# Routed experts in 21 tiles of 128 slots instead of 28 tiles in blocks of 256

**Trace summary.** How to read it: one execution, slowest core, us unless ns; L and a number is a source line. 1 busy time by engine, 2 the same in 40 slices (tenths; PEclk the granted TensorE clock), 3 DMA queues, 4 the chain that set the end, 5 groups by cost and what they waited for, 6 DMA issues and landing times. The chain is left out here.

```text
span 997.2 us, 15387 instructions
## 1 busy us (share of the span) xinstructions
PE 913.5 (92%) x4749; PEld 778.9 (78%) x4749; DVE 590.4 (59%) x1134; ACT 457.0 (46%) x864; POOL 361.8 (36%) x446
## 2 busy tenths in 40 slices
PE   4999997999999999999999879988998999999970
PEld 3778875788888888888888668867886899999960
DVE  6787833766666666666667353431722676676624
ACT  2642242565656565656567441221200565665620
POOL 3657733434353535353533100016363212112105
PEclk9999999999999999999999999999999999999995
DMA  6144455121212121212002474421021676677517
GB/s 245 64 170 138 148 185 130 36 71 52 73 51 74 49 74 49 74 49 74 18 19 70 136 218 113 161 97 55 1 91 29 235 271 242 246 252 254 175 52 221
DMA packets 71819, 118.69 MB, mean 119 GB/s; under 512 B 30688, under 2 KB 45600, under 8 KB 68320
## 3 DMA queue, kind: packets, MB, share of 16 engines
q1 hardware_dynamic: 64816, 74.04, 23.5%
q0 software_dynamic: 5952, 42.28, 12.5%
q10 hardware_dynamic: 1008, 1.84, 0.5%
HBM read 88.68 MB, written 29.46 MB: 118 GB/s over the span
## 5 line engine op out<-in xcount | busy, mean ns | idle before, releaser
L747 POOL TENSOR_SCALAR probs<-probs,row_inv 112x487 f32<-112x487 f32 x128 | 86.6, 689 | 180.3 <-DVE row_inv L881 180.3
L817 ACT ACTIVATE probs<-bank,neg_bias,rq 112x487 f32<-112x487 f32 x128 | 97.0, 758 | 59.3 <-DVE neg_bias L895 58.0
L794 ACT ACTIVATE p_t_hi<-bank 125x448 fp32r<-125x448 f32 x128 | 69.6, 544 | 50.5 <-PE bank L969 50.4
L871 DVE TENSOR_TENSOR p_t_lo<-bank,p_t_hi 125x448 fp32r<-125x448 f32 x128 | 79.3, 620 | 17.2 <-ACT p_t_hi L794 16.1
L887 DVE TENSOR_REDUCE row_max<-bank 112x1 f32<-112x487 f32 x128 | 83.9, 655 | 4.2 <-PE bank L997 3.5
L180 PE MATMUL bank<-wctx_hi,ctx_t_hi 128*125 128x512 f32 x192 | 79.7, 415 | 1.4 <-PEq L268 0.9
L969 PE MATMUL bank<-ident,probs 112*125 112x112 f32 x512 | 77.0, 273 | 0.0
L969 PEld LDWEIGHTS bank<-ident,probs 112*125 112x125 f32 x512 | 73.0, 188 | 4.6
L180 PE MATMUL bank<-expert_hi,xg_t_hi 128*128 128x352 f32 x224 | 75.2, 336 | 1.5 <-DVE xg_t_lo L1751 1.4
L181 PE MATMUL bank<-wctx_lo,ctx_t_hi 128*125 128x512 f32 x192 | 76.2, 397 | 0.0
L182 PE MATMUL bank<-wctx_hi,ctx_t_lo 128*125 128x512 f32 x192 | 75.9, 396 | 0.0
(11 more groups left out here) (230 smaller groups left out, 2347.7 us busy)
## 6 DMA issues: line engine op xcount, KB each, us to landing
wraw<-in_wqkv SPq DMA_DIRECT2D x8, 1024.0 KB, 5.1
q_roped<-q_out SPq DMA_DIRECT2D x28, 256.0 KB, 2.0
q_tok<-q_roped SPq DMA_DIRECT2D x8, 896.0 KB, 5.6
attn_t<-o_t SPq DMA_DIRECT2D x32, 224.0 KB, 2.4
expert_rows<-y_rows SPq DMA_DIRECT2D x28, 256.0 KB, 5.9
ctx_raw<-in_ctxt SPq DMA_DIRECT2D x8, 750.0 KB, 4.7
expert_raw<-attn_t SPq DMA_DIRECT2D x3, 1024.0 KB, 6.1
up_raw<-in_sw SPq DMA_DIRECT2D x5, 512.0 KB, 5.8
```

The costliest lines, as they stand in the source:

```text
L747: nc.gpsimd.tensor_scalar(p[:, 0:NKEY], p[:, 0:NKEY], ri[:, col:col + 1], 1.0, ALU.mult, ALU.mult).then_inc(normed, 1)
L794: nc.scalar.activation(pT[g % 2][0][:, :, h * L:(h + 1) * L], pbank[h % 2][0:CR, 0:NKT * L].rearrange("r (t l) -> r t l", t=NKT), ACT.Copy ...
L817: nc.scalar.activation(Pm[(g % 2) * REP + h][:, 0:NKEY], sbank[h % 2][0:L, 0:NKEY], ACT.Exp, bias=nb[:, col:col + 1], scale=c["rq"][:, bas ...
L871: nc.vector.tensor_tensor(pT[g % 2][1][:, :, h * L:(h + 1) * L], pbank[h % 2][0:CR, 0:NKT * L].rearrange("r (t l) -> r t l", t=NKT), f32(p ...
```

**Old kernel.**

| | before |
|---|---|
| time, median of 3 | 998.65 us |
| the profiled execution's span | 997.2 us |
| TensorE busy | 913.5 us (92%) |
| VectorE busy | 590.4 us (59%) |
| ScalarE busy | 457.0 us (46%) |
| GpSimd busy | 361.8 us (36%) |
| first turning of routed rows (TensorE) | 770.1 us |
| last output store of a tile begins / first gather back begins | 968.2 / 971.0 us |

**Reference program.**

```python
logits = jnp.einsum('td,ed->te', X, gate_w)
scores = jax.nn.sigmoid(logits)
_, idx = jax.lax.top_k(scores + router_bias[None, :], K)       # K = 2
w = jnp.take_along_axis(scores, idx, axis=1)
w = w / jnp.clip(jnp.sum(w, axis=-1, keepdims=True), 1e-12)
gate_full = jnp.zeros((T, E)).at[jnp.arange(T)[:, None], idx].set(w)
h1 = jnp.einsum('td,edh->eth', X, W1)                           # 512 -> 352
h3 = jnp.einsum('td,edh->eth', X, W3)
y = jnp.einsum('eth,ehd->etd', jax.nn.silu(h1) * h3, W2)        # 352 -> 512
out = jnp.einsum('etd,te->td', y, gate_full) + shared(X)
```

**Patch.** Blocks become one tile of 128 slots; 21 are enough in the worst case. The tiles are walked alternately from two halves of the block list (0, 11, 1, 12, ...), so that each of the two buffers sees consecutive blocks. When the block two steps earlier has the same expert, the index is raised by 8192, out of bounds, and the gather leaves the buffer as it is. The splitting is still done for every tile, in two pieces of 1408 values (up) and two of 768 (down), of which the second down remainder is computed on GpSimd. Up and down weights have buffers, gathers and semaphores of their own. The loops over blocks are unrolled, and all indices are converted at once.

```diff
-SLOTS = 256
+SLOTS = 128
 NBLK = (NT * TOPK + E * (SLOTS - 1)) // SLOTS
-TILES = SLOTS // 128
-NTILE = NBLK * TILES
+NEVEN = (NBLK + 1) // 2
+EU, ED = KT * EW1, EJ * DM
+EW = EU + ED
+NO_LOAD = 8192.0
+def block_at(i):
+    return i // 2 + (i % 2) * NEVEN
...
+def gather_weights(nc, dst, src, routed, i):
+    return nc.gpsimd.indirect_dma_start(dst, None, src, bass.IndirectOffsetOnAxis(ap=routed["widx"][:, i:i + 1], axis=0),
+                                        bounds_check=E * 128 - 1, oob_is_err=False)
+def gather_rows(nc, dst, src, routed, i):
+    t = block_at(i)
+    return nc.gpsimd.indirect_dma_start(dst, None, src, bass.IndirectOffsetOnAxis(ap=routed["xidx"][:, t:t + 1], axis=0))
...
# router, VectorE
-                    V.tensor_copy(routed["widx"][0][:], routed["wrow"][:, 0:1]).then_inc(wset, 1)
+                    then(V.tensor_tensor(held[:], ex[:, 2:], ex[:, :NBLK - 2], ALU.is_equal))
+                    then(V.scalar_tensor_tensor(out=routed["wrow"][:, 2:], in0=held[:], scalar=NO_LOAD, in1=routed["wrow"][:, 2:],
+                                                op0=ALU.mult, op1=ALU.add))
+                    V.tensor_copy(routed["widx"][:], routed["wrow"][:]).then_inc(wset, 1)
...
# GpSimd
+                def load_up(i):
+                    if i >= 2:
+                        pool.wait_ge(up_lo, 2 * (i - 1))
+                    gather_weights(nc, raw[i % 2][:, 0:EU], io["wup"], routed, i).then_inc(up_in[i % 2], 16)
+                def load_down(i):
+                    if i >= 2:
+                        pool.wait_ge(down_lo, i - 1)
+                        pool.wait_ge(down_lo2, i - 1)
+                    gather_weights(nc, raw_down(i % 2), io["wdown"], routed, i).then_inc(down_in[i % 2], 16)
...
+                load_up(1)
+                load_down(1)
+                for i in range(NBLK):
+                    par = i % 2
+                    if i + 2 < NBLK:
+                        load_up(i + 2)
+                        pool.wait_ge(xt, i + 1)
+                        gather_rows(nc, xg[par][:], scratch["x2"], routed, i + 2).then_inc(x_in[par], 16)
+                    pool.wait_ge(down_hi, 2 * i + 2)
+                    cols = down_cols(1)
+                    nc.gpsimd.tensor_tensor(wdl[par][:, cols], raw_down(par)[:, cols], f32(wdh[par][:, cols]), ALU.subtract).then_inc(down_lo2, 1)
+                    if i + 2 < NBLK:
+                        load_down(i + 2)
...
# ScalarE
+                for i in range(NBLK):
+                    if i >= 2:
+                        y_copy(i - 2)
+                    if i + 1 < NBLK:
+                        up_split(i + 1, 0)
+                    act.wait_ge(h1_done, i + 1)
+                    if i:
+                        act.wait_ge(u_set, i)
+                    nc.scalar.activation(sil[:], h1b[i % 2][:, 0:INTER], ACT.Silu).then_inc(silu_s, 1)
+                    if i:
+                        u_hi(i - 1)
+                    if i + 1 < NBLK:
+                        up_split(i + 1, 1)
+                        x_hi(i + 1)
+                    down_split(i)
...
# VectorE
+                for i in range(NBLK):
+                    if i:
+                        down_rest(i - 1)
+                    if i + 1 < NBLK:
+                        up_rest(i + 1, 0)
+                    if i:
+                        u_lo(i - 1)
+                    dve.wait_ge(silu_s, i + 1)
+                    dve.wait_ge(h3_done, i + 1)
...
+                    if i + 1 < NBLK:
+                        x_lo(i + 1)
+                        up_rest(i + 1, 1)
```

More of the change, by code:

```diff
@@ L77, in constants @@
         "c_before": np.triu(np.ones((128, 128), np.float32), 1),
-        "c_block": np.ascontiguousarray(np.broadcast_to(np.arange(NBLK, dtype=np.float32), (128, NBLK))),
+        "c_block": np.ascontiguousarray(np.broadcast_to(np.array([block_at(i) for i in range(NBLK)], np.float32), (128, NBLK))),
         "c_row": np.arange(128, dtype=np.float32).reshape(128, 1),
@@ L153, in build @@
             "w0": const_sb("expert_raw0", [128, EW]),
-            "table": const_sb("slots", [128, NTILE, 2]),
+            "table": const_sb("slots", [128, NBLK, 2]),
             "wrow": const_sb("weight_rows", [128, NBLK]),
-            "widx": [const_sb(f"weight_index{i}", [128, 1], I32) for i in range(2)],
-            "xidx": [const_sb(f"token_index{i}", [128, 1], I32) for i in range(2)],
+            "widx": const_sb("weight_index", [128, NBLK], I32),
+            "xidx": const_sb("token_index", [128, NBLK], I32),
             "slot": const_sb("slot_of", [128, TOPK, NTT], I32),
             "xg": [const_sb(f"x_rows{i}", [128, DM]) for i in range(2)],
-            "w_in": [ctx.enter_context(nc.semaphore(f"expert_in{i}")) for i in range(2)],
+            "up_in": [ctx.enter_context(nc.semaphore(f"expert_up_in{i}")) for i in range(2)],
+            "down_in": [ctx.enter_context(nc.semaphore(f"expert_down_in{i}")) for i in range(2)],
             "x_in": [ctx.enter_context(nc.semaphore(f"rows_in{i}")) for i in range(2)],
@@ L1284, in shared_pair @@
         blk, row, ex = sb("block_index", [128, NBLK]), sb("row_index", [128, 1]), sb("block_expert", [128, NBLK])
+        held = sb("held_over", [128, NBLK - 2])
         pay, pos = sb("payload", [128, TOPK, NTT, 2]), sb("positions", [128, TOPK, NTT])
-        zeros = sb("empty_slots", [128, NTILE * 2])
+        zeros = sb("empty_slots", [128, NBLK * 2])
         NSMALL = 6 + NTT
@@ L1346, in _ @@
                         pool.wait_ge(wset, 1)
-                        nc.gpsimd.indirect_dma_start(routed["w0"][:], None, io["wex"],
-                                                     bass.IndirectOffsetOnAxis(ap=routed["widx"][0][:], axis=0)).then_inc(routed["w_in"][0], 16)
+                        gather_weights(nc, routed["w0"][:, 0:EU], io["wup"], routed, 0).then_inc(routed["up_in"][0], 16)
+                        gather_weights(nc, routed["w0"][:, EU:], io["wdown"], routed, 0).then_inc(routed["down_in"][0], 16)
                     for s in range(2):
@@ L1511, in _ @@
                         dve.wait_ge(table_in, 16)
-                        for i in range(2):
-                            V.tensor_copy(routed["xidx"][i][:], routed["table"][:, i, 0:1]).then_inc(xset, 1)
+                        V.tensor_copy(routed["xidx"][:], routed["table"][:, :, 0]).then_inc(xset, 1)
             @block.tensor
@@ L1575, in _ @@
                     mm.then_inc(d_done, 1)
[L1578 to L1586, removed]
 def experts(nc, io, scratch, out, banks, c, x1, routed):
@@ L1601, in experts @@
         waited = sem("waited")
-        assert NBLK % 2 == 0 and TILES == 2
-        CUTS = [kt * EW1 for kt in range(KT + 1)] + [KT * EW1 + DM * EJ // 2, EW]
-        NP = len(CUTS) - 1
+        UHALF, DHALF = EU // 2, ED // 2
         raw = [routed["w0"], sb("expert_raw1", [128, EW])]
-        wh = [sb(f"expert_hi{i}", [128, EW], F32R) for i in range(2)]
-        wl = [sb(f"expert_lo{i}", [128, EW], F32R) for i in range(2)]
+        wuh = [sb(f"expert_up_hi{i}", [128, EU], F32R) for i in range(2)]
+        wul = [sb(f"expert_up_lo{i}", [128, EU], F32R) for i in range(2)]
+        wdh = [sb(f"expert_down_hi{i}", [128, ED], F32R) for i in range(2)]
+        wdl = [sb(f"expert_down_lo{i}", [128, ED], F32R) for i in range(2)]
         xg, table = routed["xg"], routed["table"]
@@ L1617, in experts @@
         ob = [sb(f"out{i}", [128, DM]) for i in range(2)]
-        w_in, x_in = routed["w_in"], routed["x_in"]
-        widx_set, xidx_set, whi, wlo = sem("weight_idx"), sem("token_idx"), sem("expert_his"), sem("expert_los")
+        up_in, down_in, x_in = routed["up_in"], routed["down_in"], routed["x_in"]
+        up_hi, up_lo, down_hi, down_lo, down_lo2 = (sem(n) for n in (
+            "expert_up_his", "expert_up_los", "expert_down_his", "expert_down_los", "expert_down_los2"))
         xt, xhi, xlo = sem("x_turned"), sem("xg_his"), sem("xg_los")
@@ L1627, in experts, with up_cols, down_cols, raw_down @@
         h1b, h3b, yb, xtb, utb = banks[0:2], banks[2:4], banks[4:6], banks[6], banks[7]
-        def gather(dst, src, index):
-            return nc.gpsimd.indirect_dma_start(dst, None, src, bass.IndirectOffsetOnAxis(ap=index, axis=0))
+        def up_cols(p):
+            return slice(p * UHALF, (p + 1) * UHALF)
+        def down_cols(p):
+            return slice(p * DHALF, (p + 1) * DHALF)
+        def raw_down(par):
+            return raw[par][:, EU:]
         with nc.Block() as block:
@@ L1634, in _ @@
             def _(sp):
[L1635 to L1641, removed]
+                for i in range(NBLK):
+                    sp.wait_ge(y_read, i + 1)
+                    sp.dma_start(scratch["y"][block_at(i) * 128:(block_at(i) + 1) * 128, :], ys[i % 2][:]).then_inc(y_out[i % 2], 16)
                 for t in range(NTT):
@@ L1649, in _ @@
             def _(pool):
[L1650 to L1667, removed]
@@ L1672, in _ @@
                 for i in range(2):
```

(210 more changed lines are left out.)

8 lines of the change are left out of this document (2 added, 6 removed).

**Effect.** New time over old: 0.9824, so faster.

The kernel takes 981.77 us (median; 978.47 to 984.15) against 999.69 us before on the same chip (the median with one run more than in the table ahead): a ratio of 0.9824, 95% interval 0.9802 to 0.9846. It is 18 us faster, where the seven tiles that went were worth 7 x 6.78 = 47.

A forecast was written before the change was run, and what follows sets the result against it. TensorE was taken to bound the expert stage at 6.78 us a tile. 998.65 - 47 (seven tiles) + 7 (ScalarE's order) + 9 (fresh gathers) + 4 (first tile) = 972, lowered to 968 us for partly hidden stalls, range 954 to 986.

The forecast's parts named there:

- TensorE limits the stage, seven tiles are worth 47 us: Expert stage: TensorE is the limit at 6.78 us a tile; removing seven of 28 tiles saves 47 us.
- ScalarE and VectorE come to 6.2 and 6.1 us a tile and barely fit; ScalarE's order makes it 7.1; 7 us given back: Expert tiles: doubled splitting barely fits under 6.78 us; ScalarE's in-order wait makes about 7.1, giving back 21 x 0.3 = 7 us.
- VectorE's operations keep their durations beside GpSimd: Weight splitting: VectorE's 6.1 us a tile counted 1.60 us per 1408-wide piece and one 768-wide piece, the other on GpSimd.
- Six fresh weight gathers cost 1.5 us each, 9 us: Expert stage: most gathers are skipped; some six fresh ones add 1.5 us each, 9 us in all.
- The first tile waits 4 us longer: Start of the expert stage: the second block's up weights are split ahead of the first tile's first SiLU, adding 4 us.
- Sum: Whole kernel: 998.65 - 47 + 7 + 9 + 4 = 972 us, lowered to 968.
- stalls that might hide: Expert stage: the added stalls may partly hide, so the forecast went from 972 to 968 us.
- If skipping failed, a tile would take 10.7 us and the kernel 1034: Weight gathers: few skipped, 2.23 MB weights and 0.52 MB rows a tile at 256 GB/s; about 1034 us; chance of slower 0.04.
- The other half of that rival: Weight gathers: skipped ones cost like real ones, 10.7 us a tile, about 1034 us; chance of slower 0.04.

**Why the prediction was right in direction and 14 us too low.**

The main cause of the outcome: the seven tiles that went saved 7 x 6.78 = 47 us, and about 30 of it was given back in the expert stage, most of that to GpSimd. Its in-order list had to issue two weight gathers for each tile even where they move nothing, and it had taken over half of a subtraction that it can't do while VectorE does its own. With the skipped gathers not issued the kernel took 965.01 us instead of 981.77, with the subtraction put back on VectorE 973.87, and with both 957.07: 16.8 and 7.9 us alone, 24.7 together. With both the time for each tile fell from 7.55 to 6.85 us, and TensorE was busy 15.00 of 15 us. Between the first tile and the first gather back the traces of the two kernels differ by 22.2 us; 1.5 of it lie in the first two tiles, where traces of the same work differ as much. With GpSimd relieved by both edits some 7.5 of the 30 us are left, 4.1 of them after the last tile's rows are turned, where fresh weights still come late.

The time lies inside the stated range of 954 to 986 us, but that is partly luck: the main loss had no term in the sum, and the range was wide enough to hold it.

Below, the turning of a tile's token rows, which TensorE does once for each tile, marks where a tile begins.

Point by point:

- *TensorE limits the stage, seven tiles are worth 47 us.* Right as a term: once GpSimd was relieved, the plain tiles ran at 6.85 us.
- *ScalarE and VectorE come to 6.2 and 6.1 us a tile and barely fit; ScalarE's order makes it 7.1; 7 us given back.* This step failed in its reason and in its size. ScalarE's durations were right (1.38 us for a 1408-wide piece), and its order costs almost nothing: with GpSimd relieved the kernel does the same splits in the same order in 6.85 us a tile. (21 x 0.3 is also 6.3 and not 7.) GpSimd was left out of the sum. It had 9.60 us of work in 50 before and 40.02 after. The time for a tile became 7.55 us, and over the 14 tiles of the plain stretches this cost 11.3 us (between the turnings of the token rows of tiles 2 and 5, 8 and 16, 16 and 19 lay 21.73, 60.39 and 24.07 us, less 14 x 6.78).
- *VectorE's operations keep their durations beside GpSimd.* Taken for granted in the 6.1 us, and wrong. Two-input subtractions from SBUF on the two engines exclude each other: with the skipped gathers not issued a 768-wide one took 2.59 us on VectorE (mean) while GpSimd ran its own, and 0.95 us with GpSimd's gone.
- *Six fresh weight gathers cost 1.5 us each, 9 us.* The term was mis-sized, in number and in price. Two after the first pair, at tiles 6 and 20, cost 7.7 and 7.4 us (three tiles around tile 6 took 28.00 us less 3 x 6.78; the last two, up to the first gather back, took 10.01 + 20.59 us, less 6.78 and the 16.47 that the end took before), 15.0 us. With these two gathers skipped as well, and their weights left out, the kernel was 13 us faster. At tile 6 it wasn't bandwidth but GpSimd's lateness: the gather went out 1.6 us after the turning of tile 5's rows, and with GpSimd relieved, 2.6 us before it, the three tiles took 20.84 us, 0.3 more than plain ones. At tile 20 the gather, issued just as early, took 8.8 us to land instead of 6.6, and the end took 20.57 us against 16.47 before: 4.1 us stayed, from a cause that is open.
- *The first tile waits 4 us longer.* Near: the first two tiles took 18.28 us against 15.02, 3.3 us. In the trace where only the two later gathers were skipped as well, and the start was the same, they took 16.71 us, 1.7 more than before; so the term is 1.7 to 3.3.
- *Sum.* 998.65 - 47.5 + 11.3 + 15.0 + 3.3 = 981. The prediction had 7 + 9 + 4 = 20 where 30 came, and then took off another 4 us for stalls that might hide; they did not.
- *If skipping failed, a tile would take 10.7 us and the kernel 1034.* Right in kind: with nothing skipped it took 1014.08 us in one run, slower than before, at 9.73 us a tile; the traffic averaged 283 GB/s in the middle of the stage and not 256. The other half of that rival, a skipped gather that costs like a real one, came true on GpSimd's queue (0.99 us for either) and not in the traffic, which fell from 256 to 74 GB/s.

The exclusion agrees with the Trainium skill, SBUF — State Buffer, section "Who interferes with whom": a VectorE instruction with two SBUF inputs contends with a GpSimd instruction that reads SBUF, and the later one blocks until the first is done. The trace agrees: a 768-wide subtraction on VectorE took 2.61 us beside a GpSimd subtraction that ended 0.8 us before it, and 0.95 without one.

**What to carry to other kernels.**

When work is moved to an idle engine, or bought with more instructions on its queue, add up that engine's list for one period as well, issue gaps and waits included: here it was four entries and 7.3 us against TensorE's 6.78. An instruction that "does nothing" at run time still takes its place in an in-order list, with its waits, and delays the useful one behind it. Don't count on VectorE and GpSimd to subtract side by side when both read two operands from SBUF; here one engine alone was faster (973.87 against 981.77 us, and 957.07 against 965.01 with the skipped gathers not issued).

**What the runs showed of the hardware that was not expected.**

- A gather whose indices are all out of bounds moves nothing and still costs GpSimd's queue what a real one does: 0.99 us and 0.30 us to the next entry (the gather of fresh weights at 813.98 us took 0.99 too), and 2.1 us to its semaphore (median of the up gathers after the change, of which all but three were skipped).
- A gather on GpSimd's queue is held up by a running VectorE subtraction. After the change, in GpSimd's timeline:

```profile
872.34 0.99 POOL L1035 DMA_INDIRECT expert_raw<-in_wup,weight_index  x1 [0.30 <-issue]
873.64 1.45 POOL L1042 DMA_INDIRECT x_rows<-x_rows,token_index  x1 [0.30 <-issue]
```

  and in VectorE's:

```profile
872.04 0.68 DVE L1769 TENSOR_TENSOR xg_t_lo<-bank,xg_t_hi 128x512 fp32r<-128x512 f32 x1
872.64 1.61 DVE L1760 TENSOR_TENSOR expert_up_lo<-expert_raw,expert_up_hi 128x1408 fp32r<-128x1408 f32 x1
874.17 0.95 DVE L1765 TENSOR_TENSOR expert_down_lo<-expert_raw,expert_down_hi 128x768 fp32r<-128x768 f32 x1
```

  The first gather begins beside a subtraction that reads one operand from a PSUM bank and takes 0.99 us. The second begins beside one that reads both from SBUF, and takes 1.45: 0.53 us to the start of the next at 874.17, and 0.92 after it. It is so throughout: of the 59 gathers of weights and rows from 768 us to the end of the stage, 31 began while a 1408-wide subtraction ran on VectorE, took 1.45 to 2.28 us and ended 0.83 to 0.88 us after it; the other 28 took 0.96 to 1.02 us. So part of GpSimd's 7.3 us a tile is itself waiting behind VectorE, about 0.5 us or more in each of two gathers. That it is the reading of the gather's index that waits was not tested.
- Stalls cost more than their length. Around the fresh gather of tile 6 TensorE waited 2.35 us for rows and 1.83 us for the hidden values, and after that the chain of waits shows output matmuls following each other at 0.43 us instead of 0.23; the granted clock of the stretch, 812 to 835 us, was 0.85, so between the levels of 1.2 and 2.4 GHz, where the plain tiles had 1.00.
